# A decoder layer on eight cores: K and Q rows through DRAM in smaller pieces, interleaved with the norms

**Trace summary.** How to read it: one execution, slowest core, us unless ns; L and a number is a source line. 1 busy time by engine, 2 the same in 40 slices (tenths; PEclk the granted TensorE clock), 3 DMA queues, 4 the chain that set the end, 5 groups by cost and what they waited for, 6 DMA issues and landing times.

```text
span 339.4 us, 5459 instructions; the slowest of 8 cores (335.6 to 339.4 us)
## 1 busy us (share of the span) xinstructions
PE 241.3 (71%) x2232; PEld 155.3 (46%) x2232; DVE 191.3 (56%) x379; ACT 128.9 (38%) x220; POOL 54.3 (16%) x87
## 2 busy tenths in 40 slices
PE   6646509398008506499499699798599999799990
PEld 6334109287004102133144244234377887688890
DVE  1699596485007916369078468996723695121116
ACT  4203340476000056365165465687456511111131
POOL 7100000020000000011011111120017244123311
PEclk9965956879755855599699989999789999999996
DMA  6744000015727933378466500000000000000001
GB/s 154 76 59 98 9 1 2 0 36 143 172 103 187 219 103 93 91 220 246 113 201 200 188 0 2 2 2 1 2 2 3 2 2 0 4 2 0 0 2 62
DMA packets 12850, 23.76 MB, mean 70 GB/s; under 512 B 2904, under 2 KB 8984, under 8 KB 12436
## 3 DMA queue, kind: packets, MB, share of 16 engines
q1 hardware_dynamic: 7476, 11.27, 13.1%
q10 hardware_dynamic: 4672, 11.78, 12.4%
q0 software_dynamic: 672, 0.27, 1.1%
HBM read 20.24 MB, written 3.13 MB: 69 GB/s over the span
## 4 chain that ended last, share of the span: by engine, by line
PE 53%; DMA 17%; DVE 13%; SPq 6%; issue 5%; ACT 4%; ACTq 0%; DVEq 0%
PE psum L1484 17%; DMA q_rows<-q_scratch 8%; PE psum L1129 7%; DMA q_rows<-minus_max_rows 6%; PE psum L1112 6%; PE psum L1537 5%; PE psum L1079 5%; SPq L620 3%; SPq L631 2%; PE psum L537 2%; DMA d_fa_reward_by_group<-in_conv_rows 2%; PE psum L1573 2%; DVE max_partial L1005 2%; ACT probabilities L965 2%; PE psum L548 1%
## 5 line engine op out<-in xcount | busy, mean ns | idle before, releaser
L1005 DVE TENSOR_REDUCE max_partial<-psum 128x1 f32<-128x512 f32 (+2 forms) x112 | 64.6, 625 | 59.0 <-PE psum L1079 50.3
L1079 PE MATMUL psum<-k_rows,q_rows 100*128 100x512 bf16 (+2 forms) x160 | 45.8, 351 | 34.8 <-DMA q_rows<-q_scratch 32.9
L965 ACT ACTIVATE probabilities<-psum 128x1024 f32<-128x1024 f32 (+3 forms) x72 | 50.4, 739 | 44.2 <-PE psum L1112 43.7
L1079 PEld LDWEIGHTS psum<-k_rows,q_rows 100*128 100x128 bf16 x160 | 15.8, 109 | 66.1 <-DVE max_partial L1005 26.6
L1112 PE MATMUL psum<-q_rows,k_rows 103*128 103x512 bf16 (+3 forms) x144 | 34.1, 328 | 14.4 <-DMA q_rows<-minus_max_rows 12.1
L1129 PE MATMUL psum<-probabilities,v_rows 128*32 128x512 f32 (+3 forms) x288 | 29.5, 483 | 0.3 <-ACT probabilities L965 0.2
L1484 PE MATMUL psum<-gelu_low,h_T_rounded 128*128 128x512 f32 x64 | 25.0, 391 | 1.8 <-issue 1.8
L117 POOL TENSOR_TENSOR gated_low<-gated_raw,gated_high 128x512 fp32r<-128x512 f32 x14 | 18.1, 1290 | 51.2 <-ACT gated_high L1321 25.9
L904 POOL TENSOR_SCALAR_AFFINE_SELECT probabilities<-probabilities 128x256 f32<-128x256 f32 x32 | 13.3, 417 | 76.9 <-ACT probabilities L965 76.9
L1484 PE MATMUL psum<-gated_low,h_T_rounded 128*128 128x512 f32 x64 | 25.2, 393 | 0.2 <-issue 0.2
L1484 PE MATMUL psum<-gelu_high,h_T_rounded 128*128 128x512 f32 x64 | 25.0, 390 | 0.0
(11 more groups left out here) (210 smaller groups left out, 444.4 us busy)
## 6 DMA issues: line engine op xcount, KB each, us to landing
h_T_raw<-in_h_T ACTq DMA_DIRECT2D x16, 512.0 KB, 11.9
w_T_raw<-in_w_T ACTq DMA_DIRECT2D x6, 512.0 KB, 15.3
k_rows<-k_scratch SPq DMA_DIRECT2D x4, 444.0 KB
k_scratch<-parts SPq DMA_DIRECT2D x4, 384.0 KB, 5.2
k_rows<-k_scratch SPq DMA_DIRECT2D x4, 296.0 KB
x<-in_x SPq DMA_DIRECT2D x1, 1024.0 KB, 7.7
q_scratch<-parts SPq DMA_DIRECT2D x2, 384.0 KB, 7.9
q_rows<-q_scratch SPq DMA_DIRECT2D x4, 192.0 KB
```

The costliest lines, as they stand in the source:

```text
L965: act.activation(PR[:, gs % RPS, pr, :, off:512], m.ps[:, b0:b0 + 2, off:512], ACT.Exp).then_inc(e_dn, 1)
L1005: v.tensor_reduce(mxp[:, h, tiles, c], bank.rearrange("p (a b) -> p a b", a=number), AX_X, ALU.max).then_inc(red, 1)
L1079: mm = nc.tensor.matmul(m.ps[:, bank, col:col + kn], Q[0:MASKED, HG * n + h, P * i:P * i + P], K[0:MASKED, HG * n + h, k0:k0 + kn], start= ...
```

**Starting point.**

| what | value |
| --- | --- |
| median of 3 runs | 343.61 us (341.86 to 345.6) |
| profiled execution: its own time, its span | 340.93 us, 339.4 us on the slowest core (335.6 to 339.4) |
| busy: PE, DVE, ACT, POOL | 241.3, 191.3, 128.9, 54.3 us |
| chain that ended last | PE 53%, DMA 17%, DVE 13%, SPq 6% |
| 95 to 120 us: PE busy, granted clock, DMA share | 11.61 us, 0.64, 0.72 |
| 120 to 145 us: PE busy, granted clock, DMA share | 10.70 us, 0.54, 0.32 |
| 145 to 165 us: PE busy, granted clock, DMA share | 15.40 us, 0.96, 0.80 |
| 210 to 235 us: PE busy, granted clock, DMA share | 21.72 us, 1.00, 0.01 |

**Task.**

```
x = _layernorm(x + _L0_attn_ref(x, ...))          # long convolution over 1024 positions, then a layer norm
x = _layernorm(x + _L0_xattn_ref(x, ctx, Wq, Wkv, Wout, bout))
x = _layernorm(x + _L0_ffn_ref(x, ...))           # silu gate, two 1024x1024 layers, one back to 256
# _L0_xattn_ref: 16 heads of 16, keys are the 154 context rows and then x's 1024 rows
q = x @ Wq
k, v = jnp.split(jnp.concatenate((mem, x), axis=1) @ Wkv, 2, axis=-1)
dots = jnp.einsum('bhid,bhjd->bhij', q, k) * scale
mask = j_idx > i_idx + mem_len
attn = softmax(jnp.where(mask, -inf, dots))
out = einsum('bhij,bhjd->bhid', attn, v) ... @ Wout + bout
```

**Modification.** K is split over two tiles (and two DRAM buffers): 160 context columns and the first 512 keys; the last 512 keys. The writes have semaphores of their own, a load waits only for what it reads, and early K of groups 0 and 1 is loaded ahead of Q and late K. The part steps, two-banked V copies and the two halves of the transposes go among the second half of the norms. The rows of ones in K are set by GpSimd instead of loads. SyncE issues the max rows behind all loads of K and Q; the context steps become the seventh and eighth of ten. ScalarE looks at its weight pieces during group 1. The mask for the maxima stays a TensorE matmul.

```diff
-    plan += [(kind, mt, c0, 512) for mt in range(2) for kind, c0 in (("k", 0), ("q", 0), ("k", 512))]
-    BANK = (4, 5, 0, 1)
-    V_BANK = (6, 7, 2, 3)
+    plan = [("c", 0, 0, M), ("c", 1, 0, M), ("k", 0, 0, 512), ("k", 1, 0, 512)]
+    plan += [(kind, mt, c0, 512) for mt in range(2) for kind, c0 in (("q", 0), ("k", 512))]
+    BANK = (4, 5, 4, 5, 4, 5, 0, 1)
+    V_BANK = (6, 7)
+    WRITTEN = (0, 1, 0, 1, 2, 3, 4, 5)
...
-            sp.wait_ge(wr[mt], 16 * UNITS // 2)
...
-        for n in range(FIRST_HEADS):
-            write(n)
-        load(0)
-        for n in range(FIRST_HEADS, UNITS):
+        for n in (0, 1, 2):
+            write(n)
+        for g in (0, 1):
+            load_keys(g, 0, 0, 2)
+        write(3)
+        for n in (4, 5):
             write(n)
-        for g in range(1, NG):
-            load(g)
+        for g in (0, 1):
+            load_queries(g, 2)
+            load_keys(g, 1, 3, 1)
+        for n in (6, 7):
+            write(n)
+        for g in (2, 3):
+            load_keys(g, 0, 1, 2)
+            load_queries(g, 4)
+            load_keys(g, 1, 5, 1)
...
-        for step, *args in ((deviation, 0, 0), (deviation, 0, 1), (deviation, 1, 0), (deviation, 1, 1), (normalise, 0),
-                            (normalise, 1), (deviation, 0, 2), (deviation, 0, 3), (high, 0), (high, 1), (deviation, 1, 2),
-                            (deviation, 1, 3), (normalise, 2), (normalise, 3), (high, 2), (high, 3)):
+        for step, *args in ((deviation, 0, 0), (deviation, 0, 1), (first, act, 0), (first, act, 1), (deviation, 1, 0),
+                            (deviation, 1, 1), (values, act, 0), (normalise, 0), (normalise, 1), (second, act, 0),
+                            (second, act, 1), (deviation, 0, 2), (deviation, 0, 3), (values, act, 1), (high, 0), (high, 1),
+                            (first, act, 2), (first, act, 3), (deviation, 1, 2), (deviation, 1, 3), (second, act, 2),
+                            (normalise, 2), (normalise, 3), (second, act, 3), (values, act, 2), (values, act, 3),
+                            (values, act, 4), (values, act, 5), (high, 2), (high, 3)):
...
+        for n, (high, low, raw) in enumerate((m.w, m.c)):
+            v.wait_ge(w_hi, n + 1)
+            split_low(v, high[:, :, :], low[:, :, :], raw[:, :, :]).then_inc(m.wsp, 2)
...
-    return [(kt, P, P * (kt // 2)) for kt in range(NT)] + [(NT, P, 0), (NT + 1, TAIL, 0)]
+    own = [(kt, P, P * (kt // 2)) for kt in range(NT)]
+    return own[0:6] + [(NT, P, 0), (NT + 1, TAIL, 0)] + own[6:]
...
     def sync(sp):
-        pass
+        for n in range(NG):
+            sp.wait_ge(mt_rd, n + 1)
+            sp.dma_start(Q[MASKED:MR, HG * n:HG * n + HG, :].rearrange("o h (i l) -> o (h i) l", l=P),
+                         MT[:, :]).then_inc(mr[n], 16)
...
+    LOOK_DURING = {(1, si): [ACT_PIECES[si - 4]] for si in range(4, 8)}
...
-        for i in ACT_PIECES:
-            look(i)
...
+        for rows in m.K:
+            gp.memset(rows[TR:MR, :, :], 1.0).then_inc(m.ones, 1)
...
-        m.K = area.take("k_rows", [MR, H, KP], BF16)
+        m.K = (area.take("k_rows_early", [MR, H, KE], BF16), area.take("k_rows_late", [MR, H, KP - KE], BF16))
```

More of the change, by code:

```diff
@@ L34 @@
 KT = 10
+CK = KP - L
+KE = CK + L // 2
 TAIL = KEYS - P * (KT - 1)
@@ L274, in gpsimd @@
         gp.memset(m.ident_bf[:, :], 0.0).then_inc(pool, 1)
-        gp.memset(m.mask_bf[:, :], 0.0).then_inc(pool, 1)
+        gp.memset(m.mask[:, :], 0.0).then_inc(pool, 1)
         gp.memset(m.eps[:, :], EPS).then_inc(pool, 1)
@@ L292, in gpsimd @@
             gp.memset(m.VT[32 * h:32 * h + TAIL, :, 32 * h + DH:32 * h + 32], 1.0).then_inc(pool, 1)
+        for rows in m.K:
+            gp.memset(rows[TR:MR, :, :], 1.0).then_inc(m.ones, 1)
+        gp.wait_ge(m.ones, 1)
+        gp.memset(m.K[0][TR:MR, :, M:CK], 0.0).then_inc(m.ones, 1)
         gp.wait_ge(x_ld, 16)
-        for rows, name, cols in ((m.K, "key_mask_rows", KP), (m.Q, "tile_rows", OWN)):
-            src = bass.AP(a[name].tensor, 0, [[cols, NO], [0, H], [1, cols]])
-            gp.dma_start(rows[TR:MASKED, :, :], src).then_inc(m.mask_ld, 16)
+        gp.wait_ge(m.ones, 3)
+        for rows, name, cols, first, to, n in ((m.K[0], "key_mask_rows", KP, L, 0, CK), (m.K[0], "key_mask_rows", KP, 0, CK, KE - CK),
+                                               (m.K[1], "key_mask_rows", KP, KE - CK, 0, KP - KE), (m.Q, "tile_rows", OWN, 0, 0, OWN)):
+            src = bass.AP(a[name].tensor, first, [[cols, NO], [0, H], [1, n]])
+            gp.dma_start(rows[TR:MASKED, :, to:to + n], src).then_inc(m.fixed_ld, 16)
     def scalar(act):
@@ L354, in high @@
             act.activation(m.x1h[:, kt, 512 * tg:512 * tg + 512], m.ps[:, i, :], ACT.Copy).then_inc(tr_h, 1)
[L355 to L357 removed]
+        first, second, values = m.first_part, m.second_part, m.v_copy
+        for step, *args in ((deviation, 0, 0), (deviation, 0, 1), (first, act, 0), (first, act, 1), (deviation, 1, 0),
[4 more added lines that the diff above has]
+                            (values, act, 4), (values, act, 5), (high, 2), (high, 3)):
             step(*args)
@@ L568, in tensor, with transposes @@
                     mm.then_inc(y_mm, 1)
-    def transposes(pe):
+    def transposes(pe, tg):
         pe.wait_ge(pool, 7)
-        for i in range(4):
-            kt, tg = i % 2, i // 2
-            pe.wait_ge(x1_rd, 4 * tg + 4)
+        pe.wait_ge(x1_rd, 4 * tg + 4)
+        for i in range(2 * tg, 2 * tg + 2):
+            kt = i % 2
             for j in range(4):
@@ L603, in projections @@
     p3 = sem("part3_ready")
-    wr = [sem(f"parts_written_{mt}") for mt in range(2)]
+    WRITTEN = (0, 1, 0, 1, 2, 3, 4, 5)
+    wr = [sem(f"parts_written_{n}") for n in range(6)]
     pad = sem("padding_ready")
@@ L607, in projections @@
     v_cp = sem("v_copied")
-    m.r1, m.v_cp, m.wr = r1, v_cp, wr
+    m.r1, m.v_cp = r1, v_cp
+    m.writes = [(ready, 32 if n < 2 else 16) for n, ready in enumerate(wr)]
     m.units, m.v_tiles = UNITS, len(v_plan)
+    m.pool_steps = 10 + HG
     def sync(sp):
@@ L614, in write @@
             sp.wait_ge(p3, n + 1)
-            dram, k0 = (m.q_dram if kind == "q" else m.k_dram), c0
+            dram, k0 = m.q_dram if kind == "q" else m.k_dram[c0 // 512], 0
+            if kind == "k" and c0 == 0:
+                k0 = CK
             if kind == "c":
                 sp.wait_ge(pad, 1)
[L619 to L624, removed]
-            sp.wait_ge(wr[mt], 16 * UNITS // 2)
-            hs = slice(HG * g, HG * g + HG)
-            for part, (t, run) in enumerate(TERM_RUNS):
[L628 to L634, removed]
@@ L635, in sync, with load_keys @@
-        for n in range(FIRST_HEADS):
+                cols = CK
+            sp.dma_start(dram[mt].rearrange("t p l -> p t l")[:, :, k0:k0 + cols], parts[:, n, :, 0:cols]).then_inc(wr[WRITTEN[n]], 16)
+        def load_keys(g, half, written, count):
+            sp.wait_ge(wr[written], 16 * count)
+            rows, dram = m.K[half], m.k_dram[half]
+            cols = rows.shape[2]
+            for part, (t, run) in enumerate(TERM_RUNS):
+                source = (g // 2 * 3 + part) * P * cols + HG * (g % 2) * cols
+                src = bass.AP(dram.tensor, source, [[0, run], [H // 2 * cols, DH], [1, HG * cols]])
+                sp.dma_start(rows[DH * t:DH * (t + run), HG * g:HG * g + HG, :], src).then_inc(m.qk_ld[g], 16)
@@ L636, in sync, with load_queries @@
+        def load_queries(g, written):
+            sp.wait_ge(wr[written], 16)
+            for t, run in TERM_RUNS:
+                to = m.Q[DH * t:DH * (t + run), HG * g:HG * g + HG, :]
+                src = bass.AP(m.q_dram.tensor, g // 2 * 3 * P * OWN + HG * (g % 2) * OWN,
+                              [[H // 2 * OWN, DH * run], [OWN, HG], [1, OWN]])
+                sp.dma_start(to, src).then_inc(m.qk_ld[g], 16)
+        for n in (0, 1, 2):
             write(n)
-        load(0)
-        for n in range(FIRST_HEADS, UNITS):
+        for g in (0, 1):
+            load_keys(g, 0, 0, 2)
@@ L683, in vector @@
-    def vector(v):
[L684 to L695, removed]
-                            ALU.subtract).then_inc(p3, 1)
-        for first, last in ((0, FIRST_HEADS), (FIRST_HEADS, UNITS)):
-            for n in range(first, last):
-                remainder(n)
-                if n > first:
-                    third_part(n - 1)
-            third_part(last - 1)
+        gp.memset(parts[:, 0:2, :, M:CK], 0.0).then_inc(pad, 1)
@@ new lines, in second_part, with first_part, v_copy @@
+    def second_part(act, n):
+        kind, mt, c0, cols = plan[n]
+        act.wait_ge(r1, n + 1)
+        act.activation(parts[:, n, 1, 0:cols], rest[:, n % 4, 0:cols], ACT.Copy).then_inc(p2, 1)
+    def first_part(act, n):
+        kind, mt, c0, cols = plan[n]
+        act.wait_ge(qk_mm, n + 1)
+        act.activation(parts[:, n, 0, 0:cols], m.ps[:, BANK[n], 0:cols], ACT.Copy,
```

(115 more changed lines are left out.)

103 lines of the change are left out of this document (29 added, 74 removed).

**Forecast.** Transfers, not arithmetic, were taken to bound the kernel where the change acts. From 343.6 us, 21.5 came off for earlier first scores (118 us) and 6 for two later row loads: about 316 us, 8 in 10 within 304 to 329.

**Outcome.** The edit cost 2.8% of the run time.

The changed kernel took 354.15 us (median of 4 runs, 350.67 to 354.82) where the kernel before took 343.97: a ratio of 1.0279, 95% interval 1.0191 to 1.0367. It is slower, by some 2 to 4%. Some executions of these kernels ran with one die at a lower granted clock and took longer; every kernel's time here is the median of the others.

A forecast was written before the change was run, and what follows sets the result against it.

The forecast's parts named there:

- the row load kept at 7.6 us: Before the first scores: loading the first row maxima still takes 7.6 us, though now issued behind loads of groups 2 and 3.
- its strongest way to a slower time, 348 us: Weight loads and loads of groups 2 and 3 crowd first maxima and Q rows by 27 us; slower at all: 0.03.
- its other case of 327: Group 0 starts no earlier and only TensorE's second wait, for group 1, goes: about 327 us; no chance of its own.
- Its 305: Loads run ahead of the reductions and row loads take 3 us: about 305 us; no chance of its own.
- Group 0 starts at 92 us instead of 103.: TensorE's first wait for K and Q: early K loaded during the second half of the norms, ending it at 92 us.
- Group 1 there when group 0's reductions end: TensorE's second wait: group 1's K and Q are loaded by the end of group 0's reductions, 15.13 us after their start.
- Two later row loads, 3 us each, 6 us gained.: Later max-row loads, 6.99 and 5.45 us on the chain, take 3 us each when SyncE issues them: 6 us gained.
- Moving ScalarE's looks at its weights into group 1: ScalarE's checks of its weight pieces move into group 1, where ScalarE was said to have room; no cost charged.

**Why the prediction was wrong.**

The prediction was 316 us, faster; the kernel took 354.15, slower by 2.8%.

**The main cause of the outcome.** K and Q come back from DRAM in four groups of heads. For each group a small load then adds minus the row maxima to Q; call it a row load. The change moved the row loads from GpSimd's queue to SyncE's, behind all K and Q loads, and that queue is slow, because of the shape of the K loads. The first row load took 27.3 us from ready to landed, where it had taken 7.9 before; for the last 14 us nothing computed and the DMA engines were 0.15 busy. Both halves were shown: with all four row loads back on GpSimd's queue, and nothing else, the kernel took 336.39 us, 17.8 less; with them left on SyncE's queue, and the K loads of 48 and 32 partitions cut into loads of 16, it took 324.99, 29 less. The K loads of the kernel before have the same shape, and while its TensorE waited for group 1, from 120 to 129.5 us, the DMA engines were 0.25 busy. So the waits that the change set out to remove probably had this cause too; K loads were not cut in that kernel, so this is not shown.

**The step that failed: "the row load kept at 7.6 us".** The prediction said that SyncE's queue would hold the loads of groups 2 and 3 ahead of this load, and yet charged the time that it took on another queue. It took 27.3 us from ready to landed, 14.05 of them from its issue. The trace before had a better price: a Q load that stood behind other loads on SyncE's queue landed 27.36 us after its issue. By that price the sum ends about 20 us later, at 336. Up to the first scores the forecast was 35.6 us short (117.7 us by its sum, 153.3 measured): 19.9 by this load and 16.5 by the late start of group 0, less 0.9 between the two. The prediction had even named such a wait as its strongest way to a slower time, 348 us, and gave the slower side a chance of 0.03. That 348 does not come from its own terms: one more wait of 27 us gives 343 from the 316 and 354 from its other case of 327. Its 305 is not worked out in it either.

**"Group 0 starts at 92 us instead of 103."** This failed too: it started at 108.5, later than before. Two causes were measured. With the ones in K set by small loads again instead of fills, so that the convolution ended earlier (below), group 0 started at 98.9 to 104.5 us, in the median 6 us earlier. With the K loads cut to 16 partitions, and the convolution as late as in the changed kernel, it started at 91.5 to 97.9, in the median 13 us earlier: early K of two groups goes ahead of the Q that group 0 needs, on the same slow queue, and the Q write, which had landed 12.45 us after its issue, now took 2.77. Order was not the remedy. With the early K loads put behind these writes (and the first row load on GpSimd's queue), the first Q write landed in 2.6 us, but group 0 started only 1.5 us earlier, and the kernel took 351.67 us against 343.67 without this edit. With the cut K loads the first scores came at 119 to 126 us, against 118 in the prediction: its times could be met, but not at the rate at which the queue worked off the K loads as they were. Whether the kernel before would gain as much from cut K loads was not tried, so how much of the 324.99 us is owed to the change is open.

**Group 1 there when group 0's reductions end.** Right: that stretch is 10.5 us shorter.

**"Two later row loads, 3 us each, 6 us gained."** About right in size on most cores: from the first scores to the end the median core gained 6.5 us, and there the queue was empty again, so that the third row load landed some 3 to 4 us after it was ready. On the slowest core the second took 5.63 us and the stretch gained only 0.8. Moving ScalarE's looks at its weights into group 1 was taken to be free; three of them (1.15, 1.04 and 1.04 us) lie on the chain of that core. What they cost was not tried by itself, nor was the new place of the context steps, so the gain can't be put down to the row loads alone.

**What the prediction left out: the convolution.** It did not price the fills; the convolution's output came 8.0 us later on the slowest core, 9.0 in the median. GpSimd's fill of the early K rows with ones (9.05 us) held VectorE until 15.2 us, and with the fill of the late K rows behind it (7.00 us) pushed the loads of the mask rows to 23 us, where TensorE's issue gaps grew from 4.8 to 6.0 us to 8.7 to 10.1. With the ones by small loads again the kernel took 345.40 us, 8.8 less, and some 2.6 us of the delay were left. With only the mask rows loaded later, the gaps fell to 5.2 to 6.8 us and the convolution's output came about 3 us earlier.

**The two gains together.** With the first row load and the ones both put back, the kernel took 338.41 us, 15.7 us less, where 10.5 and 8.8 had been measured singly. On the median core it was 13.6, for 7.7 and 7.6: the two losses are nearly independent.

**Why the K loads are slow.** While the first row load waited, two packets of SyncE's queue, rows of K, were under way for over 95% of the time on all eight cores, so no more than two of the 16 engines had work. The Trainium skill, "DMA: Bandwidth & Descriptors", section "Why a DMA increments its semaphore by 16 and not by 1", says that a load runs on the largest number of engines up to 16 that divides the outermost sizes of both sides, which gives, as an estimate, 3 and 2 engines for the K loads with 3 and 2 repeats outermost. The trace agrees: two packets under way while the last K loads were worked off, and a DMA share of 0.99 while K and Q were loaded once every K load had 16 rows outermost on both sides. A third of the row load's own packets did not have to wait (16 of 48, 1.4 us after issue).

**What stays open.** The trace does not name the engine of a packet. Cut K loads together with GpSimd's row loads and small loads of ones were not tried.

**What to carry to other kernels.**

A small load on the critical chain costs what stands ahead of it on its queue: price it by the landing time of transfers already on that queue, not by its own time elsewhere, and look at the DMA share while it waits: here a share of 0.15 said that the loads ahead of it, not the bandwidth, were the limit. Before loads are reordered, look at their shape: 16 rows outermost instead of 3 or 2 repeats was worth 29 us here, more than any order or queue that was tried. An early fill on an idle engine is not free when another engine works beside it: putting the fills back was worth 8.8 us. And compare stretches on the median core as well as on the slowest, whose tail alone hid a gain of 6.5 us here.

**What the runs showed of the hardware.**

- On one queue with bytes and order unchanged, K loads of 16 partitions each in place of 48 and 32 raised the DMA share between 95 and 108 us from 0.61 to 0.99, and the rate from 150 to 213 GB/s, at twice as many K loads issued.
- A small load behind K loads on one queue waited while only two packets at a time were under way (over 95% of some 11 us, 52 GB/s, all eight cores); a third of its own packets had gone ahead.
- A GpSimd fill over only 7 partitions (10752 elements each, 9.05 us) kept VectorE from finishing two scalings of 64 elements, 0.41 us without it, until the fill ended. The Trainium skill, "SBUF — State Buffer", section "SBUF: two separate sides", says that the two engines share a port pair: a GpSimd instruction, or a VectorE one in a two-port mode, holds it for its whole length while the other is blocked. The trace agrees: the scalings last 5.27 us, to within 0.1 us of the fill's end; in which mode they ran is not in it. Not every step of VectorE was held: the four sums during the second fill (7.00 us), with one input in PSUM, took 2.48 us as in the kernel before.
- TensorE's issue gaps, one after each 128 matmuls with as many weight loads, grew while GpSimd's mask-row loads were under way (8.7 to 10.1 us in three, 5.2 to 6.8 with these loads put behind the convolution).
